# Layer norm's statistics and centring one head slot earlier in a fused decoder block

### What is the reference?

```python
x = x + self_attention(_layernorm(x), ...)   # 16 heads, 3 branches, gated
x = x + cross_attention(_layernorm(x), ctx_1024, ...)
x = x + feed_forward(_layernorm(x), ...)

def _layernorm(x, axis=-1, eps=1e-05):
    m = jnp.mean(x, axis=axis, keepdims=True)
    v = jnp.var(x, axis=axis, keepdims=True)
    return (x - m) / jnp.sqrt(v + eps)

# in self-attention, on the normed x:
scores = (x @ w_imp)[..., 0]
_, idx = jax.lax.top_k(scores, KEEP)          # KEEP = 64
idx = jnp.sort(idx, axis=1)
sel = jnp.take_along_axis(x, idx[:, :, None], axis=1)
...
a1 = _attn(q, k1, v1, causal=True)            # latent keys
a2 = _attn(q, ks, vs, causal=False)           # keys of the 64 selected tokens
a3 = _attn(q, kw, vw, causal=True)            # window keys
out = g[:, 0] * a1 + g[:, 1] * a2 + g[:, 2] * a3
```

### What was edited?

VectorE's `statistics` of row `c + 1` moves from slot 0 of period `c` to the end of slot 15 of period `c - 1` (written as `statistics(c + 2)` there), with a wait until the scaling of the row before is done. ScalarE's `norm` is split: `centre`, two activations, runs in slot 0 and `scale`, two more, stays in slot 1. The two comparisons that make `pick` become `scalar_tensor_tensor` with the second factor read as a broadcast. On the transfer queue, the store of the finished row and the load of `xin` move from slot 8 to slot 10, and the load of the residual row from slot 12 to slot 14.

```diff
--- before.py
+++ after.py
@@ -454,7 +454,7 @@
                         transpose(c - 1, HEADS - 1)
                     if h and cur:
                         transpose(c, h - 1)
-                    if h == 8:
+                    if h == 10:
                         if prev:
                             s_x1.wait_ge(sp, c - 1, 1)
                             sp.dma_start(x1_dram[bass.ds(c - 1, 1)].rearrange("o p c -> p (o c)"),
@@ -463,7 +463,7 @@
 
                             s_xn.wait_ge(sp, c + 1, 2)
                             load(c + 2, xin, s_x)
-                    if h == 12 and cur:
+                    if h == 14 and cur:
 
                         s_out.wait_ge(sp, c, 0)
                         load(c, xres, s_xres)
@@ -716,14 +716,16 @@
             def copy(out, src, sig, scale=1.0):
                 act.activation(out, src, ACT.Copy, scale=scale).then_inc(sig.sem, 1)
 
-            def norm(r, par):
-
-                s_root.wait_ge(act, r, 1)
-
+            def centre(r):
+
+                s_ln.wait_ge(act, r, 5)
                 s_selT_ps.wait_ge(act, r, 0)
                 for i in range(TT):
                     act.activation(xn[:, i, :], xin[:, i, :], ACT.Identity, bias=meanvar[:, i, 0:1], scale=-1.0)\
                         .then_inc(s_xn.sem, 1)
+
+            def scale(r):
+                s_root.wait_ge(act, r, 1)
                 for i in range(TT):
                     s_xn.wait_ge(act, r, i + 1)
                     copy(xn[:, i, :], xn[:, i, :], s_xn, scale=rstd[:, i:i + 1])
@@ -840,8 +842,10 @@
                         take(r, r % 2, step)
                     if c < 0 and h in HALVED_IN:
                         upper_weights(*HALVED_IN[h])
+                    if h == 0 and nxt:
+                        centre(c + 1)
                     if h == 1 and nxt:
-                        norm(c + 1, 1 - par)
+                        scale(c + 1)
                     if h == 4 and nxt:
                         normed_latents(c + 1)
                     if h == 13 and nxt:
@@ -941,6 +945,7 @@
                 for i in range(TT):
                     dve.bn_stats(stats[:, i, :], xin[:, i, :]).then_inc(s_ln.sem, 1)
                 s_ln.wait_ge(dve, r, 2)
+                s_xn.wait_ge(dve, r - 1, 4)
 
                 dve.tensor_copy(held[:, 0:1], stats[:, 0, 0:1])
                 for i in range(TT):
@@ -988,8 +993,9 @@
                 dve.tensor_copy(rank[:, :], step_bank(r, "rank")[:, 0:2]).then_inc(s_rankop.sem, 1)
                 s_rankop.wait_ge(dve, r, 10)
                 for i in range(TT):
-                    dve.tensor_scalar(pick[:, i, :], iota64[:, :], rank[:, i:i + 1], chosen[:, i:i + 1],
-                                      ALU.is_equal, ALU.mult).then_inc(s_rankop.sem, 1)
+                    dve.scalar_tensor_tensor(pick[:, i, :], iota64[:, :], rank[:, i:i + 1],
+                                             chosen[:, i:i + 1].to_broadcast([P, KEEP]),
+                                             ALU.is_equal, ALU.mult).then_inc(s_rankop.sem, 1)
 
             def products(r, step, src, table, width, scale=None):
 
@@ -1123,8 +1129,10 @@
                             take(r, r % 2, step)
                     if c < 0 and h in HALVED_IN:
                         lower_weights(*HALVED_IN[h])
-                    if nxt and h == 0:
-                        statistics(c + 1)
+                    if c < 0 and h == 0:
+                        statistics(0)
+                    if c + 2 < B and h == HEADS - 1:
+                        statistics(c + 2)
                     if nxt and h == 6:
                         chosen_columns(c + 1)
                     if nxt and h == 10:
```

### What did one profiled run look like?

One profiled execution on the slowest core, in us unless ns is written; L12 is line 12 of the kernel. 1 busy time (PEld: TensorE's weight loads), 2 busy tenths in 40 slices (PEclk: granted clock), 3 DMA queues, 4 the chain that ended last, 5 costly groups with the idle time before them and its releaser, 6 DMA issues. The chain is left out here.

```text
span 1822.7 us, 46049 instructions
## 1 busy us (share of the span) xinstructions
PE 1566.5 (86%) x17582; PEld 1196.3 (66%) x17582; DVE 1392.2 (76%) x3295; ACT 1277.8 (70%) x3076; POOL 930.1 (51%) x679
## 2 busy tenths in 40 slices
PE   3899999999999999999999999956889977975049
PEld 2567677676776776776767767635777756864048
DVE  4778778788788887887887888645998754689876
ACT  3677878778778778787787787744888854586443
POOL 1466666566566666665665666534566630033410
PEclk7999999999999999999999999976999987998579
DMA  4499999999999999999999999965777853355524
GB/s 182 105 191 180 177 194 182 191 173 189 195 174 192 189 187 190 189 177 195 186 179 198 186 182 178 192 126 137 151 153 162 164 117 110 119 194 202 195 88 128
DMA packets 633195, 309.81 MB, mean 170 GB/s; under 512 B 572304, under 2 KB 585616, under 8 KB 632592
## 3 DMA queue, kind: packets, MB, share of 16 engines
q1 hardware_dynamic: 632976, 306.87, 82.9%
HBM read 50.69 MB, written 33.55 MB: 46 GB/s over the span
## 5 line engine op out<-in xcount | busy, mean ns | idle before, releaser
L894 POOL TENSOR_TENSOR PH<-Pr,PH 128x896 f16<-128x896 f32 x256 | 483.2, 1888 | 112.5 <-ACT PH L717 112.5
L820 ACT ACTIVATE Pr<-ps,nmax 128x256 f32<-128x256 f32 (+2 forms) x1536 | 451.9, 403 | 116.5 <-DVE nmax L1087 116.1
L650 PE MATMUL ps<-QK 96*128 96x512 f32 (+2 forms) x1536 | 499.3, 442 | 3.7 <-ACT Pr L820 2.4
L875 POOL TENSOR_TENSOR st<-rot 128x512 f32<-128x512 f32 (+1 forms) x208 | 211.6, 1018 | 364.0 <-DVE rot L1004 363.9
L650 PEld LDWEIGHTS ps<-QK 96*128 96x128 f32 x1536 | 214.3, 193 | 98.3 <-issue 87.2
L717 ACT ACTIVATE PH<-Pr 128x896 f16<-128x896 f32 x256 | 243.3, 950 | 33.1 <-DMA PT<-PH 19.0
L1083 DVE TENSOR_REDUCE nmax<-ps 128x2 f32<-128x512 f32 x256 | 174.8, 683 | 55.2 <-PE ps L650 55.0
L678 PE MATMUL ps<-V_upper,PT 128*128 128x33 f16 x2048 | 168.5, 178 | 16.2 <-DMA PT<-PH 16.1
L678 PEld LDWEIGHTS ps<-V_upper,PT 128*128 128x128 f16 x2048 | 162.1, 97 | 25.6 <-issue 20.9
L681 PE MATMUL ps<-V_upper,PT 128*128 128x33 f16 x2048 | 168.3, 178 | 0.0
L679 PE MATMUL ps<-V_lower,PT 128*128 128x32 f16 x2048 | 168.2, 177 | 0.0
(11 more groups left out here) (310 smaller groups left out, 4570.6 us busy)
## 6 DMA issues: line engine op xcount, KB each, us to landing
QK<-st SPq DMA_DIRECT2D x256, 312.0 KB, 5.4
u_scratch<-ubuf SPq DMA_DIRECT2D x16, 768.0 KB, 3.8
ubuf<-u_scratch SPq DMA_DIRECT2D x16, 768.0 KB, 4.6
PT<-PH SPq DMA_TRANSPOSE x288, 4.9
xin<-in_x SPq DMA_DIRECT2D x16, 256.0 KB, 4.0
x_residual<-in_x SPq DMA_DIRECT2D x16, 256.0 KB, 4.6
x_scratch<-x_residual SPq DMA_DIRECT2D x16, 256.0 KB, 4.0
x<-x_scratch SPq DMA_DIRECT2D x16, 256.0 KB, 3.0
```

The source lines that it names most:

```text
L650: return pe.matmul(out, left, right, start=start, stop=stop, skip_group_check=True)
L820: m = act.activation(out, src, ACT.Exp, bias=nmax[:, h % 2, c:c + 1])
L875: pool.tensor_tensor(out, first, second, ALU.add).then_inc(s_rot.sem, 1)
L894: pool.tensor_tensor(both[:, 1, :], Pr[:, h % 2, :], both[:, 0, :], ALU.subtract)\
```

### What were the times without the change?

| | |
|---|---|
| time, median of 3 (lowest, highest) | 1827.24 us (1826.08, 1830.87) |
| profiled execution: time, span | 1824.46 us, 1822.7 us |
| share of the span: TensorE, VectorE, ScalarE, GpSimd | 86%, 76%, 70%, 51% |
| 584.80 to 656.00 us (one row's 71.2 us): TensorE, VectorE, ScalarE, GpSimd busy | 69.53, 57.72, 56.28, 44.53 us |
| the same stretch: granted TensorE clock, DMA share | 1.00, 1.01 |
| L991 `pick`, 24 instructions from 300 to 1180 us | 20.6 us, mean 899 ns |
| L949 `vareps`, 16 instructions: min, median, max | 169, 1122, 1128 ns |

### Did it help?

Slower: a run takes 0.74% more time than it did.

The changed kernel takes 1842.42 us (median of 7 runs, 1839.6 to 1848.42) against 1830.04 us for the kernel before (7 runs, 1826.08 to 1834.45): a ratio of 1.0074, interval 1.0055 to 1.0093, or 12 to 14 us more.

A forecast was written before the change was run, and what follows sets the result against it. TensorE was taken to bound the self-attention stage; 0.4 to 0.5 us later a row over 15 rows made 6 to 8 us of loss, other terms nothing. Forecast 1834 us, range 1814 to 1844 us.

The forecast's parts named there:

- the moved row transfers: Transfer queue: moving the store, the load of `xin` and the residual row's load to later slots was given nothing.
- The delay by the statistics: VectorE, end of slot 15: statistics delay maxima, exponentials and scores by 1.3 us; transposes start 0.4 to 0.5 us later.
- The two terms behind the net: Self-attention, each row: statistics make ScalarE reach the scaling 1.3 us later; centring moved ahead takes 0.91 us off before it.
- The addition of epsilon: VectorE, in the statistics: taken at its shortest, 0.17 us instead of 1.13 us, as GpSimd is idle at the new place.
- The comparisons: VectorE, slot 7: picked-column comparisons, 0.9 us each, two a row, get shorter; given nothing since TensorE waits for nothing there.
- The other side: Statistics in VectorE's wait for value copies: 1.4 us wait shrinks 0.9 us or vanishes, 1808 to 1813 us; faster: 0.25.

### Why the prediction had the direction right and half of the cause

- **The main cause of the slowdown, the moved row transfers, was given nothing.** The step that failed is "I give that and the moved row transfers nothing". With the transfers moved alone the kernel took 0.50% more (about 9 us), with the layer norm's move alone 0.26%, and with both 0.74%. The store of the finished row and the load of `xin` in slot 10 instead of 8 alone cost 0.56%, within the noise the same as all three transfers. In the row read most closely the two transfers, 512 KB, came to stand 4.7 us ahead of the next row's first group of keys and queries, 1.25 MB, instead of 11.6 us. The transpose of probabilities issued behind the group landed late, 9.1 us after its issue instead of 7.9 us; TensorE waited 1.91 us for it, and ScalarE, which may not overwrite its source earlier, 2.62 us, and up to 3.2 us in another row. There were signs in the trace before: the 16 DMA engines showed a mean busy share of 1.01 in a row, and waits for these transposes already existed (2.3 us on TensorE and 9.3 us on ScalarE over twelve rows).
- **The delay by the statistics was right in mechanism, and its net size about right.** Forecast: the statistics stand 1.3 us in front of the maxima of head 0, ScalarE's exponentials and TensorE's scores follow late, the centring gives 0.9 us back, and 0.4 to 0.5 us a row remain. With the layer norm's move alone TensorE's two waits grew by 0.5 us a row and the kernel by 0.26%, 5 us, where 6 to 8 us were forecast. In one row of the changed kernel the delay was 1.33 us, and the waits were 1.66 and 0.63 us in place of 1.42 us, 0.87 us more and so above the forecast. The two terms behind the net were both put too high. With the statistics a few instructions earlier in the same slot, in VectorE's wait for ScalarE, the loss of the whole change fell from 0.74% to 0.12%, by 11 us, where 1.3 us in 15 rows would be 20 us (TensorE still waits 2.3 us for the exponentials there, over twelve rows). With the centring back in slot 1 the loss rose to 1.22%, by 9 us, where 0.91 us in 15 rows would be 14 us. So, one by one, the statistics' place cost 0.62%, the moved transfers 0.50%, and the centring gave 0.48% back.
- **TensorE's clock** was no term of the sum. Over twelve rows the profiled execution of the changed kernel took 13.5 us more than that of the kernel before, 874.6 against 861.1 us; 4.9 us of them are idle time of TensorE, and 8.6 us are added to its busy time for the same matmuls. The granted clock was 0.50, its lower level, for about 17 us of these rows, right behind waits of 1.4 to 1.7 us, and 1.00 in all of those of the kernel before. These are one execution of each.
- **The addition of epsilon** was taken at its shortest, 0.17 us instead of 1.12, because GpSimd is idle at the new place. The trace of the changed kernel has a median of 169 ns and at most 171 ns for the 16. In VectorE's gap, beside GpSimd's subtraction, it is back at a median of 1140 ns. In the row read of each it ends when that subtraction ends: 647.73 and 647.70 us in the kernel before, 639.75 and 639.73 us with the statistics in the gap. The Trainium skill's "SBUF — State Buffer", section "SBUF: two separate sides", says that VectorE, with an operation in a two-port mode or with two SBUF inputs, and GpSimd take a shared pair of ports as an exclusive lock, and that one waits for the whole instruction of the other; the trace agrees with such a wait, with these numbers, and no run shows which mode the addition is in.
- **The comparisons** were forecast to get shorter and to matter for nothing. The second half holds as far as the runs tell: the other two parts, 0.26% and 0.50%, give the 0.74% without them, though the intervals leave room for about 0.3%, and the comparisons were not changed alone. The first half was wrong: a median of 1198 ns after and 1182 ns before, a mean of 885 and 899 ns. The same section of the Trainium skill names VectorE operations with two SBUF inputs among those that wait for that lock, and in the new form both inputs, `iota64` and the broadcast `chosen`, are in SBUF; but the old form took as long, so no run here shows that this input costs anything.
- **The size of the loss** was 7 us forecast against 12 measured, inside the stated range, which reached 1844 us. The time lies 1.6 us from that end, and that it lies inside is luck as far as the transfers go: their 9 us were forecast at nothing, and the layer norm's part came out about 2 us smaller than forecast.
- **The other side**, faster if VectorE reached the statistics in its gap, named the right condition: the change doesn't put them there, and the run that does removes the new wait. That run still has the moved transfers and comes out level with the kernel before; the norm's move into the gap without the transfers was not tried. Taking the 0.50% of the transfers off its 0.12% gives an estimate of 0.4% or 7 us of gain, about half of the 14 us and more that were put on this way.

### What carries over to other kernels?

Before work is moved into an "earlier slot", read where in that slot each engine is back to back and where it waits; a few instructions' difference in position was worth 0.62% here, most of the loss. A wait is only worth its length if what feeds it isn't pushed back by the same move. And where the DMA engines are busy all the time, as here, moving a transfer is a change of its own: look at what large transfers follow it in the queue, and at who waits for the small ones behind them.

### What was not expected of the hardware?

Waits of TensorE cost more than their length in some rows, through its clock. The granted clock fell to 0.50, the lower of its two levels (1.2 of 2.4 GHz), right behind the new wait in front of the scores. Windows of the changed kernel (us; busy time of PE, PEld, DVE, ACT and POOL; granted clock; DMA share; GB/s):

```profile
798.00:804.00 6.00, 4.34 (x65) 3.04 (x64) 4.54 (x11) 2.94 (x9) 3.54 (x3) 0.96 1.02 225
804.00:810.00 6.00, 6.00 (x34) 4.19 (x33) 4.55 (x11) 5.97 (x17) 3.86 (x4) 0.50 0.78 170
810.00:816.00 6.00, 6.00 (x78) 4.42 (x77) 4.41 (x19) 5.59 (x17) 4.67 (x4) 0.97 0.45 103
```

TensorE had waited 1.66 us for the exponentials until 803.30. In the view by time the transposes behind it took half again as long:

```profile
803.30 1.90 PE L650 MATMUL ps<-QK 96*128 96x512 f32 x2 [1.66 <-ACT Pr L822]
...
806.91 1.06 PE L490 MATMUL ps<-ident,xn 128*128 128x128 f32 x4
```

One of these transposes takes 421 ns where it took 273 ns. The transposes ran like this in 5 of the last 15 rows of the changed kernel's profiled execution, in 4 with the norm whole in slot 1, in 2 with the norm's move alone, and in none of the kernel before and the other four runs. Between about 220 and 1090 us the clock itself also fell once with the transfers moved alone and once with the store and `xin` alone, at 792.3 and 499.7 us, each time behind a wait of 1.9 us for the transposed probabilities. In the same stretch of the changed kernel three of the falls follow a wait of 1.66 us and one a wait of 1.39 us, while the kernel before has waits of up to 1.4 us there and no fall, so no single length of wait decides it. The two rows with the most time at the lower clock took 74.1 and 74.2 us; several others took about 72.5 us. The Trainium skill's "TensorE: Matmul & The Clock Gate", section "HAM oscillation — how this bites in real kernels", describes waits for data, longer ones than these, after which the next matmuls start at the low clock; the trace agrees on that order of events, and shows it behind waits of 1.4 to 1.9 us.

How much of the loss this is can be read over twelve rows, from the transposes of one row to those twelve later (us; busy time of PE; granted clock; DMA share; GB/s). In this order: the kernel before, the norm's move alone, the transfers alone, the changed kernel.

```profile
219.00:1080.10 861.10, 836.39 (x9696) 1.00 1.02 186
220.30:1086.10 865.80, 838.67 (x9697) 1.00 0.98 185
223.10:1093.20 870.10, 839.93 (x9696) 1.00 1.02 184
223.00:1097.60 874.60, 844.98 (x9697) 0.99 0.97 183
```

The norm's move adds 2.3 us of busy time and 2.4 us of idle time, the transfers 3.5 and 5.5 us, and the two together 8.6 and 4.9 us. So the totals add up (4.7 and 9.0 us against 13.5 us), but not in kind: in the changed kernel the loss shows for the larger part as slower matmuls and not as waits. The clock was at its lower level for about 17 us of these rows of the changed kernel, and for 3.4 us in each of the two runs with one move. The changed kernel's waits for `PT` are 2.6 us on TensorE and 10.0 us on ScalarE from 220 to 1095 us, hardly more than before, although the runs show that the transfers cost their half per cent there too. These are single executions, that of the changed kernel the slowest of its seven, and why the clock falls more often with both moves together was not settled.
